# Attention scores from four float32r products, two heads side by side in TensorE's row halves, in place of six bf16 products

## The chip, the cores and the metric

One NeuronCore of one Trainium2 chip. The metric is the device time of one launch in microseconds (us); below, the median of three runs. TensorE ("PE") multiplies matrices, ScalarE ("ACT") does exponentials, VectorE ("DVE") and GpSimd ("POOL") do elementwise work, SyncE ("SP") issues nearly all DMAs.

## The reference, cut to what matters

Thirty-two images, each with 77 text tokens. The image becomes 729 patch tokens of width 192 (a convolution with 16x16 patches at stride 8), a class token is put in front and the text behind: N = 807 tokens. Then one transformer block: layer norm, attention with 12 heads of width 16, a projection, a second layer norm and a soft mixture of experts.

```python
qkv = x @ qkv_w.T + qkv_b                       # N x 576: q, k, v of 12 heads, 16 wide
attn = einsum('bhnd,bhmd->bhnm', q, k) * 16 ** -0.5
attn = softmax(attn, axis=-1)
out = einsum('bhnm,bhmd->bhnd', attn, v)
```

All of it is float32. Per image the scores are 12 matrices of 807 x 807.

## The kernel before, in words

The kernel works on one image after the other, and three images overlap. In step i the attention of image i runs, image i+1 is prepared (patches, layer norm, q, k and v) and image i-1 is finished (projection, experts, output). Names used below: N = 807, NP = 808, HF = 404 (half the tokens), NT = 7 token tiles of 115 (TS) or 117 (TL, the last).

**Attention in quarters.** A step has 84 quarters, numbered q. The 12 heads are 3 groups of 4; a *unit* is one group and one token tile (21 units); a *quarter* is one head j of a unit. In quarter (unit, j), the PE program (`step` of `@block.tensor`) issues

- a *score pair*, `scores` (matmul on L484): head j, one unit ahead. Stationary operand is a tile of Ks (98 rows x 115 keys), moving operand is Qs (98 rows x 404 queries), once for each half of the queries, into two PSUM banks of `ps_s`;
- in j = 1 and 2 a *weighing*, `weigh` (L500): four float32 matmuls, one per head of the unit, 17 columns of v as stationary operand and 404 columns of `probs` as moving one. They lie in four column tiles of the array (`tile_position=(0, 32 * j)`);
- in the 45 quarters that the table `FILLS` lists, a *fill*: one piece of another image's work, all in float32. Fills of kinds "conv", "xnT", "qk", "v" and "bound" prepare image i+1 through the PSUM bank `ps_a`; the others finish image i-1 through `ps_c`. The order is thus written out by hand, and each engine's program walks through the same quarters.

ACT takes the exponential of each pair (`exps`, L574, 808 columns) as soon as it is there. `ps_s` is double: pair n waits until exponential n-2 is done. In quarter 80 each engine reads a flag from memory and branches on it; the branch with `maxima` isn't taken with this data.

**How the scores keep float32's accuracy.** q and k are split into three bf16 parts each (high, middle, low). Of the nine products of parts the six largest are kept: 6 x 16 = 96 contraction rows a head (`KB = 6`, `Q_PARTS`, `K_PARTS`), and two rows more for a shift (zero unless `maxima` runs; Ks holds ones there, set once). All four heads of a group stand in the same 98 partitions, one after the other in the free dimension.

**Making the parts.** Six "qk" fills (q = 36, 39, 42, 45, 49, 52) compute q and k transposed, three chunks of 128 rows in two halves. Each is drained by ACT (`copy_qk`, L591: adds the bias, writes `f`, frees `ps_a`). DVE then writes the high part (L711), takes the largest absolute value for the flag (L712) and subtracts (L715, `r`). POOL writes middle and low (`split`, L1035 and L1038). SP writes a chunk's three parts to `scr_parts` in device memory (`write_parts`, L268) and later loads each head group back with 12 DMAs, one per block of 16 rows of Qs and of Ks (`load_group`, L276), and one for the shift rows (`load_shift`). Group 1 is loaded at the start of the step that uses it, group 2 after a third of it, group 0 of the next image after two thirds; the scores of the next image's first unit wait for it in quarter 80.

Of the kernel before, what the change touches and what calls it, by code (L numbers as in the profile page):

```python
# [28 lines left out]
BF16 = mybir.dt.bfloat16  # L29
# [18 lines left out]
KB = 6  # L48
KR = KB * HD
KS = KR + 2  # L50
# [3 lines left out]
Q_PARTS = (0, 0, 1, 1, 0, 2)  # L54
K_PARTS = (0, 1, 0, 1, 2, 0)
# [12 lines left out]
    hi_ready=6, r_ready=6, mid_ready=3, parts_ready=3, parts_written_0=16, parts_written_1=16, parts_written_2=16,  # L68
    group_loaded_0=192, group_loaded_1=192, group_loaded_2=192, m_loaded=384, shift_written=16,
    shift_loaded_0=16, shift_loaded_1=16, shift_loaded_2=16, s_filled=84, exp_done=84, pv_done=42,  # L70
# [10 lines left out]
def early_fusion(nc, B, t, scr_parts, scr_shift, out):  # L81

    with ExitStack() as ctx:
# [9 lines left out]
        setup_done = ctx.enter_context(nc.semaphore("setup_done"))  # L93

# [54 lines left out]
        shift = sb("shift", [NH, 2, NP], BF16)  # L149
# [72 lines left out]
        def _(sp):  # L222
# [56 lines left out]
            def load_shift(g, half):  # L279
                sp.dma_start(Qs[KR:KS, half], scr_shift[:, 4 * g:4 * g + 4])\  # L280
                    .then_inc(sem[f"shift_loaded_{g}"], 16)
# [12 lines left out]
            def send_shift(a, half):  # L294
                sp.wait_ge(sem["shift_ready"], upto("shift_ready", a, 1))
                sp.dma_start(scr_shift.rearrange("s h n -> h s n"), shift[:]).then_inc(sem["shift_written"], 16)
                sp.wait_ge(sem["shift_written"], upto("shift_written", a, 16))
                load_shift(0, half)
# [12 lines left out]

            sp.wait_ge(setup_done, 1)
# [3 lines left out]
            def step(i, prep, att, fin, parity, ahead=True):  # L316
                if att:
# [3 lines left out]
                    sp.wait_ge(sem["shift_written"], upto("shift_written", i, 16))  # L321
                    load_group(1, 1 - parity, "group_loaded_1")
                    load_shift(1, 1 - parity)
# [4 lines left out]
                if att:  # L328
# [3 lines left out]
                    load_shift(2, parity)  # L332
                if prep:
                    write_parts(i + 1, 1 - parity)

                    sp.wait_ge(sem["s_filled"], upto("s_filled", i, 56))
                    for c in range(3):
                        sp.wait_ge(sem[f"parts_written_{c}"], upto(f"parts_written_{c}", i + 1, 16))
                    load_group(0, 1 - parity, "group_loaded_0")
                if prep:  # L340
# [5 lines left out]
                    with sp.Else():  # L346
                        sp.sem_inc(sem["m_loaded"], PER["m_loaded"])
                        sp.dma_start(scr_shift, t["no_shift"]).then_inc(sem["shift_written"], 16)
                        sp.dma_start(Qs[KR:KS, 1 - parity], t["no_shift"][:, 0:4]).then_inc(sem["shift_loaded_0"], 16)
# [16 lines left out]
        def _(pe):  # L366
# [108 lines left out]
            def scores(b, unit, j, half):  # L475
# [4 lines left out]
                if tile == 0 and j == 0:  # L480
                    pe.wait_ge(sem[f"group_loaded_{g}"], upto(f"group_loaded_{g}", b, 192))
                    pe.wait_ge(sem[f"shift_loaded_{g}"], upto(f"shift_loaded_{g}", b, 16))
# [22 lines left out]
            def maxima(a, half):  # L505

                pe.wait_ge(sem["group_loaded_0"], upto("group_loaded_0", a, 192))
                for head in range(NH):
                    g, j = divmod(head, 4)
                    if j == 0 and g:  # L510
                        pe.wait_ge(sem["m_loaded"], upto("m_loaded", a, 192 * g))
                    at = half if g == 0 else 1 - half
                    for tile in range(NT):
# [5 lines left out]
                        for hf in range(2):  # L519
                            lo = hf * (HF - 1)  # L520
                            last = mm(ps_s[0:TL, n % 2, hf, 0:HF], Qs[0:KR, at, j, TS * tile:TS * tile + TL],
                                      Ks[0:KR, at, j, lo:lo + HF], start=True, stop=True)
# [42 lines left out]
        def _(act):  # L565
            def exps(b, unit, j, half):
# [7 lines left out]
                nc.scalar.activation(probs[0:m, (half + unit) % 2, j].rearrange("p (a n) -> p a n", a=2),  # L574
# [10 lines left out]

            def copy_qk(a, k, half):
                c, hf = divmod(k, 2)
# [531 lines left out]
```

## Time and profile before

| | |
|---|---|
| median of 3 runs | 4133.36 us (4129.53 to 4142.29) |
| span of the profiled execution | 4141.0 us |
| PE busy (matmuls) | 3957.9 us, 96% |
| weight loads | 2144.0 us, 52% |
| ACT busy | 2512.1 us, 61% |
| DVE busy | 1871.2 us, 45% |
| POOL busy | 494.8 us, 12% |
| DMA | 249.45 MB, mean 60 GB/s |

For the profiled execution no time beside its span was recorded; the span is 7.6 us above the median of the three runs and within their range. Busy shares are averages. Matmuls are pipelined, so that a record of a matmul is longer than the distance to the next one: how long a matmul holds the engine is read from the chain, or from start to start. A float32 matmul leaves two records in the trace (the weighing of four matmuls is "x8"), a bf16 one leaves one. The trace lists each matmul's weight load as a record of its own (PEld).

### The profile page before, as it was taken

Reading aid. Unit: us, or ns where it says so; the run is one execution under the profiler, and the core shown is the slowest. Engines: PE = TensorE matmul, PEld = TensorE weight load, DVE = VectorE, ACT = ScalarE, POOL = GpSimd, SP = SyncE. Lnnn points to the kernel's source line nnn. Section 1 sums busy time; section 2 is a strip of 40 time slices with the busy share of each in tenths; the row PEclk is TensorE's granted clock in tenths of the full one; section 3 lists DMA queues with packets and bytes.
Section 4 is the critical chain, followed back from the end, with each engine's and each line's share of the span. In section 5 each row is a group of like instructions: output and inputs, shape, how many; then the busy total and the mean of one; then the engine's idle time right before and its main releaser. Section 6 shows DMA issues by size and latency. Waiting matters only on the chain.

```text
span 4141.0 us, 78186 instructions
## 1 busy us (share of the span) xinstructions
PE 3957.9 (96%) x25984; PEld 2144.0 (52%) x25984; DVE 1871.2 (45%) x5500; ACT 2512.1 (61%) x3297; POOL 494.8 (12%) x357
## 2 busy tenths in 40 slices
PE   5999999999999999999999999999999999999996
PEld 3455555555554555555555545555545555545543
DVE  3354444444444444445444444544444444444433
ACT  0666666665666665666656566656566655666672
POOL 1111011111011110111110111110111101111100
PEclk6999999999999999999999999999999999999996
DMA  3322323232323232322223232323232223232220
GB/s 81 63 65 59 63 58 67 56 70 54 68 51 74 56 70 54 69 50 68 62 55 63 54 70 56 73 52 67 52 73 56 67 57 67 52 72 58 50 44 13
DMA packets 153753, 249.45 MB, mean 60 GB/s; under 512 B 24891, under 2 KB 127593, under 8 KB 153205
## 3 DMA queue, kind: packets, MB, share of 16 engines
q1 hardware_dynamic: 153204, 242.51, 27.9%
q8 instruction: 299, 4.90, 0.6%
q14 instruction: 250, 2.04, 0.2%
HBM read 163.01 MB, written 80.65 MB: 59 GB/s over the span
## 4 chain that ended last, share of the span: by engine, by line
PE 94%; issue 2%; ACT 2%; DVE 1%; SPq 0%; DMA 0%; POOL 0%; POOLq 0%; DVEq 0%; ACTq 0%
PE ps_o L500 27%; PE ps_s L484 27%; PE ps_a L380 8%; PE ps_a L399 7%; PE ps_c L425 4%; PE ps_a L383 4%; PE ps_a L413 3%; PE ps_c L438 2%; PE ps_c L471 2%; PE ps_c L458 2%; PE ps_c L432 2%; PE ps_a L392 1%; ACT probs L574 1%; PE ps_c L448 1%; PE ps_c L442 1%
## 5 line engine op out<-in xcount | busy, mean ns | idle before, releaser
L574 ACT ACTIVATE probs<-ps_s 115x808 f32<-115x808 f32 (+1 forms) x2688 | 2202.2, 842 | 1303.8 <-PE ps_s L484 1300.6
L484 PE MATMUL ps_s<-Qs,Ks 98*115 98x404 bf16 (+1 forms) x5376 | 1400.9, 356 | 93.5 <-issue 74.3
L500 PE MATMUL ps_o<-probs,v 115*17 115x404 f32 (+1 forms) x10752 | 1231.2, 528 | 0.9 <-ACT probs L574 0.9
L484 PEld LDWEIGHTS ps_s<-Qs,Ks 98*115 98x115 bf16 (+1 forms) x5376 | 606.5, 135 | 900.6 <-issue 551.5
L500 PEld LDWEIGHTS ps_o<-probs,v 115*17 115x17 f32 (+1 forms) x10752 | 181.4, 96 | 433.2 <-issue 413.2
L380 PE MATMUL ps_a<-w_conv_sb,xa_sb 128*108 128x192 f32 (+1 forms) x1792 | 360.4, 347 | 26.8 <-DVE h L697 18.4
L380 PEld LDWEIGHTS ps_a<-w_conv_sb,xa_sb 128*108 128x108 f32 (+1 forms) x1792 | 305.0, 181 | 104.0 <-DVE h L697 62.3
L399 PE MATMUL ps_a<-xnT,w_qk_sb 96*128 96x404 f32 x768 | 314.0, 532 | 4.5 <-ACT f L591 3.5
L1035 POOL TENSOR_TENSOR parts<-r,const 128x808 bf16<-128x808 f32 x96 | 168.6, 1756 | 1180.2 <-DVE r L715 1180.2
L711 DVE CAST parts<-f 128x404 bf16<-128x404 f32 x192 | 99.6, 519 | 428.8 <-ACT f L591 428.8
L1024 POOL TENSOR_TENSOR ve<-mv,const 117x7 f32<-117x7 f32 x32 | 6.7, 208 | 2104.2 <-DVE mv L767 2104.2
L591 ACT ACTIVATE f<-ps_a,b_qk_sb 128x404 f32<-128x404 f32 x192 | 114.0, 594 | 221.1 <-PE ps_a L399 220.9
L697 DVE TENSOR_TENSOR h<-ps_a,pos_sb 108x192 f32<-108x192 f32 (+1 forms) x224 | 79.8, 356 | 332.5 <-PE ps_a L383 329.0
L399 PEld LDWEIGHTS ps_a<-xnT,w_qk_sb 96*128 96x128 f32 x768 | 137.0, 193 | 146.9 <-issue 80.8
L861 DVE TENSOR_TENSOR h<-ps_c,h 117x384 f32<-117x384 f32 (+1 forms) x128 | 65.0, 508 | 296.0 <-PE ps_c L425 296.0
L383 PE MATMUL ps_a<-w_conv_sb,xb_sb 128*108 128x192 f32 (+1 forms) x896 | 190.3, 337 | 0.0
L425 PE MATMUL ps_c<-w_p_sb,oT 128*117 128x192 f32 x896 | 177.6, 339 | 9.2 <-DVE oT L845 7.2
L413 PE MATMUL ps_a<-w_v_sb,xnT 96*117 96x192 f32 (+1 forms) x896 | 172.2, 332 | 2.6 <-DVE v L734 1.3
L425 PEld LDWEIGHTS ps_c<-w_p_sb,oT 128*117 128x117 f32 x896 | 148.3, 185 | 45.2 <-issue 23.5
L1038 POOL TENSOR_TENSOR parts<-r,parts 128x808 bf16<-128x808 f32 x96 | 165.3, 1722 | 7.5
L888 DVE SCALAR_TENSOR_TENSOR y<-ps_c,crec,h 117x192 f32<-117x192 f32 x224 | 84.1, 411 | 179.5 <-PE ps_c L471 179.5
L413 PEld LDWEIGHTS ps_a<-w_v_sb,xnT 96*117 96x117 f32 (+1 forms) x896 | 153.6, 184 | 10.3 <-DVE v L734 2.3
(119 smaller groups left out, 3405.4 us busy)
## 6 DMA issues: line engine op xcount, KB each, us to landing
scr_parts<-parts SPq DMA_DIRECT2D x96, 606.0 KB, 3.0
Qs<-scr_parts SPq DMA_DIRECT2D x576, 101.0 KB, 3.8
Ks<-scr_parts SPq DMA_DIRECT2D x576, 101.0 KB, 4.9
xa_sb<-in_x SPq DMA_DIRECT2D x32, 756.0 KB, 4.8
out<-y SPq DMA_DIRECT2D x32, 486.0 KB
xb_sb<-in_x SPq DMA_DIRECT2D x64, 189.0 KB, 5.1
out<-y SPq DMA_DIRECT2D x32, 60.8 KB
scr_shift<-in_no_shift SPq DMA_DIRECT2D x32, 37.9 KB, 2.2
```

The costliest lines, as they stand in the source:

```text
L380: last = mm(o, xa[:, dc, G * (r0 + dr):G * (r0 + dr + g)], w_conv[:, q], start=(q == 0), stop=False)
L383: last = mm(o, xb[:, G * (r0 + dr):G * (r0 + dr + g)], w_conv[:, 4 + dr], start=False, stop=(dr == 1))
L399: last = mm(bank[:, 0:HF], w_qk[:, kk, 128 * c:128 * c + 128], xnT[0:96, kk, hf * HF:hf * HF + HF], start=(kk == 0), stop=(kk == 1))
L413: last = mm(bank[0:TL, n * D:n * D + D], xnT[0:kp, kk, TS * tile:TS * tile + TL], w_v[0:kp, kk], start=(kk == 0), stop=(kk == 1), skip_gro ...
L425: last = mm(bank[0:TL, n * D:n * D + D], oT[:, slab, TS * tile:TS * tile + TL], w_p[:, slab], start=(slab == 0), stop=(slab == 1), skip_gr ...
L484: last = mm(ps_s[0:rows(tile), n % 2, hf, 0:HF], Ks[:, (half + g) % 2, j, TS * tile:TS * tile + rows(tile)], Qs[:, (half + g) % 2, j, hf * ...
L500: last = mm(ps_o[32 * j:32 * j + HD + 1, hf, 0:HF], v[0:m, half, tile, 4 * g + j], probs[0:m, (half + unit) % 2, j, hf * HF:hf * HF + HF], ...
L574: nc.scalar.activation(probs[0:m, (half + unit) % 2, j].rearrange("p (a n) -> p a n", a=2), ps_s[0:m, n % 2, :, 0:HF], ACT.Exp).then_inc(s ...
L591: nc.scalar.activation(f[:, (half + c) % 2, hf * HF:hf * HF + HF], ps_a[:, 0:HF], ACT.Identity, bias=b_qk[:, c:c + 1])\
L711: V.tensor_copy(parts[:, buf, 0, cols], f[:, buf, cols]).then_inc(sem["hi_ready"], 1)
L1035: G_.tensor_tensor(parts[:, buf, 1], r[:, buf], const[:, 6, 0:1].to_broadcast([128, NP]), ALU.add)\
L1038: G_.tensor_tensor(parts[:, buf, 2], r[:, buf], parts[:, buf, 1], ALU.subtract)\
```

## The change

Each of q and k is split into two float32r parts (high and low; a write to a float32r tile rounds) in place of three bf16 ones. All four products are kept: 64 contraction rows a head (`KB = 4`). Two heads of a group stand in partitions 0 to 63 and 64 to 127. A score pair is now two heads and one half of the queries, in place of one head and both halves: stationary operands of 64 x 115 and moving ones of 64 x 404, one in each row half of the array, each with a bank of its own. There are as many matmuls, exponentials and quarters as before. ACT writes a pair's result to the same half of two heads in `probs`.

The shift rows take the last two of the 64: there the low part of q times the low part of k is left out for two of the 16 dimensions in the branch with `maxima`. In the branch taken, these rows hold the low parts as the others do; they pass through a small tensor `scr_tail` of their own. DVE makes both parts directly from PSUM (two instructions, then the maximum), ACT's `copy_qk` and POOL's `split` are gone, and so are the tiles `f` and `r`. A group is loaded with 20 DMAs (16 blocks and 4 tails), and `write_tail` is a new DMA from device memory to device memory behind the three of `write_parts`. The two DMAs of zeros in the branch taken are gone.

```diff
-KB = 6
+KB = 4
 KR = KB * HD
-KS = KR + 2
+KT = KR - 2
-Q_PARTS = (0, 0, 1, 1, 0, 2)
-K_PARTS = (0, 1, 0, 1, 2, 0)
+Q_PARTS = (0, 0, 1, 1)
+K_PARTS = (0, 1, 0, 1)
...
-        f = sb("f", [128, 2, NP])
-        r = sb("r", [128, 2, NP])
-        parts = sb("parts", [128, 2, 3, NP], BF16)
-
-        Qs = sb("Qs", [KS, 2, 4, NP], BF16)
-        Ks = sb("Ks", [KS, 2, 4, NP], BF16)
+        parts = sb("parts", [128, 2, 2, NP], F32R)
+        whole = parts[:].bitcast(F32)
+
+        Qs = sb("Qs", [128, 2, 2, NP], F32R)
+        Ks = sb("Ks", [128, 2, 2, NP], F32R)
...
+                        sp.wait_ge(sem["group_loaded_1"], upto("group_loaded_1", a, 0))
                         sp.wait_ge(sem["group_loaded_2"], upto("group_loaded_2", a, 0))
-                    sp.wait_ge(sem["parts_ready"], upto("parts_ready", a, c + 1))
-                    sp.dma_start(scr_parts[128 * c:128 * c + 128], parts[:, (half + c) % 2])\
+                    sp.wait_ge(sem["a_drained"], upto("a_drained", a, a_nth["qk", 2 * c + 1]))
+                    sp.dma_start(scr_parts[128 * c:128 * c + 128], whole[:, (half + c) % 2])\
                         .then_inc(sem[f"parts_written_{c}"], 16)
 
+            def write_tail(a):
+
+                for c in range(3):
+                    sp.wait_ge(sem[f"parts_written_{c}"], upto(f"parts_written_{c}", a, 16))
+                rows_of = scr_parts.rearrange("(h d) s n -> h d s n", d=HD)
+                sp.dma_start(scr_tail, rows_of[:, HD - 2:HD, 1]).then_inc(sem["tail_written"], 16)
+
+            def load_tail(g, half, signal):
+
+                for which, dst in ((0, Qs), (1, Ks)):
+                    src = scr_tail[NH * which:NH * which + NH].rearrange("(g a p) d n -> g p d a n", a=2, p=2)
+                    for p in range(2):
+                        sp.dma_start(dst[64 * p + KT:64 * p + KR, half].bitcast(F32), src[g, p])\
+                            .then_inc(sem[signal], 16)
+
             def load_group(g, half, signal):
 
                 for first, dst, which in ((0, Qs, Q_PARTS), (D, Ks, K_PARTS)):
-                    src = scr_parts[first:first + D].rearrange("(h d) s n -> d h s n", d=HD)
-                    for b, part in enumerate(which):
-                        sp.dma_start(dst[HD * b:HD * b + HD, half], src[:, 4 * g:4 * g + 4, part])\
-                            .then_inc(sem[signal], 16)
...
+                    src = scr_parts[first:first + D].rearrange("(g a p d) s n -> g p s d a n", a=2, p=2, d=HD)
+                    for p in range(2):
+                        for b, part in enumerate(which):
+                            n = HD if b < KB - 1 else HD - 2
+                            at = 64 * p + HD * b
+                            sp.dma_start(dst[at:at + n, half].bitcast(F32), src[g, p, part, 0:n])\
+                                .then_inc(sem[signal], 16)
+                load_tail(g, half, signal)
...
-                for hf in range(2):
-                    last = mm(ps_s[0:rows(tile), n % 2, hf, 0:HF],
-                              Ks[:, (half + g) % 2, j, TS * tile:TS * tile + rows(tile)],
-                              Qs[:, (half + g) % 2, j, hf * HF:hf * HF + HF], start=True, stop=True)
+                a, hf = divmod(j, 2)
+                for p in range(2):
+                    last = mm(ps_s[0:rows(tile), n % 2, p, 0:HF],
+                              Ks[64 * p:64 * p + 64, (half + g) % 2, a, TS * tile:TS * tile + rows(tile)],
+                              Qs[64 * p:64 * p + 64, (half + g) % 2, a, hf * HF:hf * HF + HF], start=True, stop=True)
                 last.then_inc(sem["s_filled"], 1)
...
-                nc.scalar.activation(probs[0:m, (half + unit) % 2, j].rearrange("p (a n) -> p a n", a=2),
+                a, hf = divmod(j, 2)
+                nc.scalar.activation(probs[0:m, (half + unit) % 2, 2 * a:2 * a + 2, hf * HF:hf * HF + HF],
                                      ps_s[0:m, n % 2, :, 0:HF], ACT.Exp).then_inc(sem["exp_done"], 1)
...
-                    V.tensor_copy(parts[:, buf, 0, cols], f[:, buf, cols]).then_inc(sem["hi_ready"], 1)
-                    V.tensor_reduce(top[:, c, hf:hf + 1], f[:, buf, cols], axis=AX.X, op=ALU.max,
-                                    apply_absolute_value=True)
+                    V.tensor_scalar(parts[:, buf, 0, cols], ps_a[:, 0:HF], b_qk[:, c:c + 1], None, ALU.add)\
+                        .then_inc(sem["hi_ready"], 1)
                     dve.wait_ge(sem["hi_ready"], upto("hi_ready", a, k + 1))
-                    V.tensor_tensor(r[:, buf, cols], f[:, buf, cols], parts[:, buf, 0, cols], ALU.subtract)\
-                        .then_inc(sem["r_ready"], 1)
+                    V.scalar_tensor_tensor(parts[:, buf, 1, cols], ps_a[:, 0:HF], b_qk[:, c:c + 1],
+                                           whole[:, buf, 0, cols], ALU.add, ALU.subtract)\
+                        .then_inc(sem["a_drained"], 1)
+                    V.tensor_reduce(top[:, c, hf:hf + 1], whole[:, buf, 0, cols], axis=AX.X, op=ALU.max,
+                                    apply_absolute_value=True).then_inc(sem["top_ready"], 1)
```

## Rows read from the trace of the kernel before

**Rows 1.** The page: busy time and instructions by engine; granted clock in 40 slices.

```profile
PE 3957.9 (96%) x25984; PEld 2144.0 (52%) x25984; DVE 1871.2 (45%) x5500; ACT 2512.1 (61%) x3297; POOL 494.8 (12%) x357
PEclk6999999999999999999999999999999999999996
```

**Rows 2.** The page: the chain that ended last, shares by engine and by line.

```profile
PE 94%; issue 2%; ACT 2%; DVE 1%; SPq 0%; DMA 0%; POOL 0%; POOLq 0%; DVEq 0%; ACTq 0%
PE ps_o L500 27%; PE ps_s L484 27%; PE ps_a L380 8%; PE ps_a L399 7%; PE ps_c L425 4%; PE ps_a L383 4%; PE ps_a L413 3%; PE ps_c L438 2%; PE ps_c L471 2%; PE ps_c L458 2%; PE ps_c L432 2%; PE ps_a L392 1%; ACT probs L574 1%; PE ps_c L448 1%; PE ps_c L442 1%
```

**Rows 3.** What PE waited for: us in total, times, longest us.

```profile
PE ps_s L484 <- issue: 74.3, 32, 2.9
PE ps_s L484 <- ACT probs L574: 15.2, 31, 0.9
```

**Rows 4.** Chain in order of time, 2019.8 to 2032.8 us: start us, us, what, records.

```profile
2021.10 0.48 PE ps_s L484 x2
2021.58 1.36 PE ps_a L399 x4
2022.94 0.69 PE ps_s L484 x4
2023.63 0.80 PE ps_o L500 x8
...
2025.72 1.55 PE ps_a L399 x4
2027.27 0.35 PE ps_s L484 x2
```

**Rows 5.** The same view, 2060 to 2076 us, around L471 with its 32 rows.

```profile
2061.29 0.83 PE ps_c L471 x4
2062.12 0.83 PE ps_s L484 x4
...
2065.52 1.31 PE ps_a L413 x8
```

**Rows 6.** Timeline, 2022.9 to 2025.9 us: start us, us, engine, line, what, records.

```profile
2023.47 2.32 ACT L574 ACTIVATE probs<-ps_s 115x808 f32<-115x808 f32 x3
...
2024.85 0.87 PE L500 MATMUL ps_o<-probs,v 115*17 115x404 f32 x8
```

**Rows 7.** Groups by shape: busy us, mean ns of one, idle before.

```profile
L574 ACT ACTIVATE probs<-ps_s 115x808 f32<-115x808 f32 x2304 | 1890.0, 842 | 1203.8 <-PE ps_s L484 1203.2
L715 DVE TENSOR_TENSOR r<-f,parts 128x404 f32<-128x404 f32 x192 | 109.1, 568 | 0.0
```

**Rows 8.** Chain, 0 to 115 us: the first image's parts, up to its first scores.

```profile
79.94 0.61 ACT f L591
...
81.99 1.54 POOL parts L1035
83.60 1.72 POOL parts L1038
85.34 2.84 DMA scr_parts<-parts
...
93.32 5.15 DMA Ks<-scr_parts
```

**Rows 9.** Timeline of SP, 50 to 110 us: issuing half a group's loads.

```profile
90.98 2.77 SPq L276 DMA_DIRECT2D Ks<-scr_parts  x6
```

**Rows 10.** Chain, 2000 to 2130 us: sixteen float32 records of 32 columns; quarter 80's wait.

```profile
2005.27 1.57 PE ps_c L438 x16
...
2076.19 2.21 issue
```

**Rows 11.** Two images: us, busy by engine, granted clock, DMA share, GB/s.

```profile
1080.00:1202.00 122.00, 120.94 (x824) 65.44 (x816) 58.32 (x175) 79.67 (x105) 15.42 (x11) 0.99 0.31 63
2078.00:2206.00 128.00, 127.22 (x825) 68.35 (x825) 58.09 (x171) 79.48 (x105) 15.42 (x11) 0.93 0.30 60
```

**Rows 12.** The same view, 3 us in the second of them.

```profile
2090.00:2093.00 3.00, 3.00 (x15) 1.93 (x8) 2.78 (x4) 1.25 (x2) 0.00 (x0) 0.50 0.81 151
```

More of the change, by code:

```diff
@@ L28 @@
 F32 = mybir.dt.float32
-BF16 = mybir.dt.bfloat16
+F32R = mybir.dt.float32r
 C, IMG, P, S, D = 3, 224, 16, 8, 192
@@ L78, with early_fusion @@
 START = dict(c_drained=1, out_written=1)
-def early_fusion(nc, B, t, scr_parts, scr_shift, out):
+def early_fusion(nc, B, t, scr_parts, scr_tail, scr_ones, out):
     with ExitStack() as ctx:
@@ L148, in early_fusion @@
         neg = sb("neg", [NH, NP])
-        shift = sb("shift", [NH, 2, NP], BF16)
+        shift = sb("shift", [NH, 2, NP], F32R)
         probs = sb("probs", [TL, 2, 4, NP])
@@ L295, in send_shift @@
                 sp.wait_ge(sem["shift_ready"], upto("shift_ready", a, 1))
-                sp.dma_start(scr_shift.rearrange("s h n -> h s n"), shift[:]).then_inc(sem["shift_written"], 16)
-                sp.wait_ge(sem["shift_written"], upto("shift_written", a, 16))
-                load_shift(0, half)
+                sp.dma_start(scr_tail[0:NH], shift[:].bitcast(F32)).then_inc(sem["shift_written"], 16)
+                sp.dma_start(scr_tail[NH:2 * NH], scr_ones).then_inc(sem["shift_written"], 16)
+                sp.wait_ge(sem["shift_written"], upto("shift_written", a, 32))
+                load_tail(0, half, "shift_loaded_0")
             def store(c):
@@ L310, in _ @@
             sp.sem_inc(sem["out_written"], START["out_written"])
+            sp.wait_ge(ones_made, 1)
+            for d in range(2):
+                sp.dma_start(scr_ones[:, d], neg[:]).then_inc(ones_written, 16)
             sp.wait_ge(setup_done, 1)
@@ L331, in step @@
                     load_group(2, parity, "group_loaded_2")
-                    load_shift(2, parity)
                 if prep:
                     write_parts(i + 1, 1 - parity)
+                    write_tail(i + 1)
                     sp.wait_ge(sem["s_filled"], upto("s_filled", i, 56))
-                    for c in range(3):
-                        sp.wait_ge(sem[f"parts_written_{c}"], upto(f"parts_written_{c}", i + 1, 16))
+                    sp.wait_ge(sem["tail_written"], upto("tail_written", i + 1, 16))
                     load_group(0, 1 - parity, "group_loaded_0")
@@ L520, in maxima @@
                             lo = hf * (HF - 1)
-                            last = mm(ps_s[0:TL, n % 2, hf, 0:HF], Qs[0:KR, at, j, TS * tile:TS * tile + TL],
-                                      Ks[0:KR, at, j, lo:lo + HF], start=True, stop=True)
+                            last = mm(ps_s[0:TL, n % 2, hf, 0:HF],
+                                      Qs[64 * p:64 * p + 64, at, pair, TS * tile:TS * tile + TL],
+                                      Ks[64 * p:64 * p + 64, at, pair, lo:lo + HF], start=True, stop=True)
                         last.then_inc(sem["m_filled"], 1)
@@ L584, in guess @@
                     nc.scalar.activation(rec[:], rec[:], ACT.Exp, scale=-1.0).then_inc(sem["o_guess"], 1)
-            def copy_qk(a, k, half):
-                c, hf = divmod(k, 2)
-                act.wait_ge(sem["a_filled"], upto("a_filled", a, a_nth["qk", k]))
-                if hf == 0:
-                    act.wait_ge(sem["r_ready"], upto("r_ready", a, 2 * (c - 1)))
-                nc.scalar.activation(f[:, (half + c) % 2, hf * HF:hf * HF + HF], ps_a[:, 0:HF], ACT.Identity,
-                                     bias=b_qk[:, c:c + 1])\
-                    .then_inc(sem["a_drained"], 1)
             GUESS = {0: (29, 32), 1: (57, 60), NG - 1: (0, 1)}
@@ L687, in _ @@
             dve.wait_ge(cls_placed, 32)
+            dve.wait_ge(ones_written, 32)
+            V.memset(neg[:], 0.0)
             def prepare(a, fill, half):
                 kind, k = fill
-                if kind != "qk":
-                    dve.wait_ge(sem["a_filled"], upto("a_filled", a, a_nth[fill]))
+                dve.wait_ge(sem["a_filled"], upto("a_filled", a, a_nth[fill]))
                 if kind == "conv":
@@ L804, in maxima @@
                 dve.wait_ge(sem["m_chain"], upto("m_chain", a, 2))
-                V.tensor_tensor(shift[:, 1], neg[:], shift[:, 0], ALU.subtract).then_inc(sem["shift_ready"], 1)
+                V.tensor_tensor(shift[:, 1], neg[:], shift[:, 0].bitcast(F32), ALU.subtract).then_inc(sem["shift_ready"], 1)
             def collect(b, g, hf):
@@ L1045, in step @@
                     layernorm1(i + 1)
-                    for c in range(3):
-                        split(i + 1, c, 1 - parity)
             step(-1, True, False, False, 1)
@@ L1063 @@
     inp = {k: np.asarray(v) for k, v in inputs.items()}
-    f32, bf16 = np.float32, mybir.dt.np(BF16)
+    f32 = np.float32
     B = inp["x"].shape[0]
@@ L1101 @@
         "b_up": np.repeat(inp["L0_ffn_b_up"], SLOTS, axis=0),
-        "no_shift": np.zeros((2, NH, NP), bf16),
         "minus_first": -np.tile(np.repeat([1.0, 0.0], HD), 4)[:, None].astype(f32),
```

51 lines of the change are left out of this document (20 added, 31 removed).

## The prediction

> **What bounds the kernel now.** I read the page's first two sections, then its chain, then the waits of PE, then the chain in order of time. PE has matmuls in flight 96% of the span; every other engine is under two thirds [rows 1]. That may hide waits, so the chain decides: 94% of it is PE, and weighing (L500) and scores (L484) take 27% each [rows 2]. PE hardly waits for others: 15.2 us in total for ACT; 74.3 us are quarter 80's flag, read from memory, which the change keeps [rows 3]. So the time is the sum of what PE issues, and what the change does is worth what it does to that sum.
>
> **A score pair now.** The chain gives start-to-start times. Two pairs behind a float32 fill take 0.69 us, one takes 0.35: a matmul of 404 columns costs 0.1725, a pair 0.345. Behind a weighing a pair takes 0.48. A qk fill takes 1.36 behind a pair, 1.55 behind a weighing [rows 4]. So there is a cost where the shape of the array's tiles changes: 0.135 into bf16 scores, 0.19 into a float32 fill. Row tiles show it too. L471 has 32 rows and takes 0.83 behind a pair; it is 4 records of 192 columns, and 8 such of L413 (96 rows) take 1.31, so 0.655 is its own time and 0.175 the change of shape. The two pairs behind it take 0.83, not 0.69: 0.14 again [rows 5]. Between a pair and a full-height float32 fill there is none of this, either way [rows 4]: same shape, and the next weights load beneath the running matmul.
>
> This is the point at which I leave the obvious reading ("the scores' matmuls halve"). After the change the scores have a shape that nothing else has, so that every border between scores and a fill becomes a change of shape.
>
> **The terms, per image.** I walk through the 84 quarters by the table of fills: 84 pairs in 71 unbroken runs; 33 runs begin behind a weighing or one of the 7 small fills (L448, L468, L406, L471 four times; by their operands I count them all like L471), 38 behind a full fill; 22 full fills stand directly behind a pair.
> - *Before*: 84 x 0.345 = 29.0 and 33 x 0.135 = 4.5: 33.5 us.
> - *Stream of a new pair.* Nothing here shows float32r. Bounds: a bf16 matmul (0.1725 for 404 columns) and a float32 one, of which each of two records takes 1.36 / 4 = 0.34 [rows 4]. [...] Are the two halves at work at once? Nearest row: the four column tiles of a weighing, eight records of 0.5 us each, are through in 0.87 us [rows 6], and 0.80 is the whole weighing [rows 4]. So tiles do run side by side, self-loading float32 ones too. I take one stream for both: 84 x 0.1725 = 14.5.
> - *Entering scores.* 71 changes of shape. Nearest for 4-byte weights is the fill's 0.19 [rows 4]; the low end is bf16's 0.135, and nothing at all if 64 rows aren't a change. I take 0.19: 13.5. The second half's weights I take as loading beside the first half's.
> - *Leaving scores.* Into weighings and small fills a change was paid before too. New are the 22 full fills: 22 x 0.19 = 4.2.
> - *After*: 32.2 us, 1.3 less. Over 32 images 42 us less.
>
> [...]
>
> **Off PE.** ACT: six copies an image go, and exponentials of 808 columns follow each other every (2.32 - 0.84) / 2 = 0.74 us: three take 2.32, one 0.84 [rows 6, 7]. A unit without fills would cost PE 0.71 + 0.36 + 2 x 0.80 = 2.67 and ACT 4 x 0.74 = 2.96, so there ACT becomes the later one; but the table leaves at most three quarters running without a fill, and the double `ps_s` carries over such a stretch. I count up to 1 us an image for it in the range, nothing in the sum. DVE: per fill a cast and a subtraction become two instructions reading PSUM, each about L715's 0.57 us [rows 7]; `ps_a` is free after 1.15 us instead of 0.6, and the next qk fill is three quarters (over 3 us) away. DVE is at 45%: nothing. POOL loses its two splits (1.54 and 1.72 us a chunk [rows 8]); only `write_parts` waited for them.
> SP: a group is 20 DMAs instead of 12. Six issue in 2.77 us [rows 9], so 9 us instead of 5.5, and the last landing takes 5 [rows 8]. Group 1 is issued at a step's start and needed 24 quarters later, group 2 likewise; group 0 is issued behind quarter 56 and needed in quarter 80: over 25 us each, nothing. In SP's queue the new waits (group 1's loads, the parts, the tail's own landing) stand before group 0's load, the flag and the store, which have the same 25 us; if that cover went, PE would stand in quarter 80 by as much as the load is late.
> *Without cover* is the first image. Its chain runs PE, ACT copy 0.61, DVE, POOL 1.54 and 1.72, write 2.84, loads with a last landing of 5.15 [rows 8]. There each of six fills holds `ps_a` 0.55 longer (3 us), the splits save 3.3, `write_tail` adds about 3 (as the write before it) and eight more issues 3.6: together 6 us more.
>
> **Sum.** 4141.0 (span) - 42 + 6 = 4105; the span is 7.6 above the median of the runs, so 4098 against their scale. I say **4100**.
>
> **The clock.** [...] One image took 122 us at a mean grant of 0.99, one 128 at 0.93 [rows 11]. How the stretches fall out after the change I can't derive; if images shift between these two, the total moves by some 70 us down or 140 up. That is in the range.
>
> **Rivals.**
> 1. *The second half's weights load behind the first half's, with PE standing* (slower). A float32 load of 117 columns passes every 1.57 / 16 = 0.10 us in L438, where 32 columns of stream can't be what holds it [rows 10]. Per run 0.10 more: 71 x 0.10 = 7.1, and in the 13 pairs that follow another, two loads (0.20) exceed the stream: 0.3. Per image +7.4, in total +237: **4335**. It decides from 1.3 / 71 = 0.02 us of exposed load a run. For it: one load at a time is what most rows show. Against it: eight loads of a weighing lie within what one takes.
> 2. *64 rows are no change of shape*, or it is hidden: 60 x 0.19 = 11.4 less an image: **3735**. Against it: rows 5, for 32 rows. For it: 64 is not 32.
> 3. *The halves don't overlap, or float32r takes two cycles a column*: 84 x 0.1725 = 14.5 more an image, +464: **4565**. For it: no row has a pair of row tiles or a float32r operand. That is also the case in which the change doesn't do what its description says.
> Within my own case a weight load as short as bf16's (0.135 for 0.19) gives 71 x 0.055 x 32 = 125 less: its own range is 3970 to 4200.
>
> **Chances.** My case 0.47, rival 1 0.22, rival 2 0.13, rival 3 0.13, something else (ACT binding, a late load) 0.05. This measurement can tell about 0.3% (12 us) from no change. My case is faster in four fifths, so faster 0.38 + 0.13 = 0.51, same 0.07, slower 0.42. The range 3730 to 4400 takes in all but rival 3 and a little more.
>
> **What would show it.** In the chain: a lone pair between weighings at 0.36 instead of 0.48 (0.46 by rival 1, 0.53 by rival 3); a qk fill behind a pair at 1.55 instead of 1.36 (still 1.36 by rival 2); three pairs in a row at 0.19 + 3 x 0.17. L484's share falls from 27% to about 26%, the fills' shares rise. The two matmuls of a pair start within 0.01 us of each other; 0.1 is rival 1, 0.17 rival 3. PE's waits for ACT over 60 us in total, or any wait for a DMA beyond the first image, would be wrong by my off-PE part.

## The result

The changed kernel takes 4368.34 us (median of 4 runs, 4337.01 to 4422.72) against 4131.44 (4 runs): a ratio of 1.054, 95% interval 1.049 to 1.059. By the medians it is slower by 237 us. Medians take in every run, while ratios, here and below, leave out the runs that came out over 1.5% above the fastest of their kernel (here the one of 4422.72 us). The forecast was 4100, faster. The value lies inside the stated range of 3730 to 4400 only because rival 1 (4335) had widened it, and it was not rival 1 that happened.

Cores view, the kernel before and then the changed one: span and mean granted clock of TensorE.

```profile
core 0: 4141.0 us, clock 0.948
```

```profile
core 0: 4370.0 us, clock 0.881
```

The page of the changed kernel: busy time by engine, granted clock, the chain by engine and by line, and the group of the scores.

```profile
PE 4145.8 (95%) x25984; PEld 2072.9 (47%) x25984; DVE 1928.6 (44%) x5500; ACT 2423.6 (55%) x3105; POOL 160.1 (4%) x165
PEclk6978998979889998898999987789898899979896
PE 89%; ACT 4%; issue 3%; DVE 2%; SPq 0%; DMA 0%; POOL 0%; ACTq 0%; POOLq 0%; DVEq 0%
L506 PE MATMUL ps_s<-Qs,Ks 64*115 64x404 f32 (+1 forms) x5376 | 1163.8, 456 | 124.0 <-issue 98.7
```

PE is as busy as before [rows 1], and it still waits for nobody (below). What differs is the clock row: before it has a 9 in every slice but the first and the last; now 7s and 8s stand among the 9s all along. The clock records of both traces (164 here, 68 before) are all at 1.0 or at 0.5 of full speed. So the mean gives the time spent at 0.5: 2 x (1 - 0.881) x 4370 = 1040 us, against 2 x (1 - 0.948) x 4141 = 431. That is 609 us more at half clock. If all of it had run twice as slowly, it would have cost 305 us.

Where it lies is seen by windows of one image (the trace's quarters 24 to 30 and 42 to 52, found by counting exponentials). The columns are: stretch, its length, busy us of PE, PEld, DVE, ACT, POOL with instructions, granted clock, DMA share, GB/s. The kernel before:

```profile
1878.10:1886.40 8.30, 8.30 (x74) 5.16 (x77) 4.25 (x13) 5.85 (x10) 0.00 (x0) 1.00 0.97 167
1900.80:1918.20 17.40, 17.40 (x124) 9.86 (x123) 6.80 (x15) 9.74 (x15) 7.20 (x4) 1.00 0.18 72
```

The changed kernel, the same quarters of one image:

```profile
1709.20:1719.70 10.50, 10.50 (x75) 6.28 (x77) 4.27 (x13) 5.90 (x9) 0.00 (x0) 0.78 0.94 162
1738.20:1765.50 27.30, 27.30 (x123) 13.76 (x116) 7.13 (x14) 8.23 (x11) 0.00 (x0) 0.57 0.15 61
```

The same matmuls take 27.3 us in place of 17.4. (This is one of the worse images; in others the fall is shorter or left out.) PE has a matmul in flight for the whole of both stretches: no idle time goes with this fall. Adding up the trace's clock records over 31 images, each fall counted whole in the quarter where it begins, gives at 0.5: from quarters 22 to 34 none before and 191 us after (14 images have such a fall); from 35 to 52 none before and 379 us after (25 images); around quarter 80's stall 266 us before and 311 after. So two new places make up nearly all of the difference. By the trace's gaps PE was without a matmul in flight for at most 0.2 us in the 10 us ahead of each of these 39 falls.

What PE does where the clock falls is in the chain of the changed kernel, 1735 to 1770 us:

```profile
1738.88 1.55 PE ps_a L419 x4
1740.43 0.37 PE ps_s L506 x2
1740.80 1.54 PE ps_c L468 x14
1742.34 0.95 PE ps_s L506 x3
1743.29 1.48 PE ps_o L522 x8
1744.77 2.99 PE ps_a L419 x4
1747.76 0.61 PE ps_s L506
1748.37 1.48 PE ps_o L522 x8
1749.85 2.38 PE ps_c L478 x14
```

Up to the fill L468 (disp: seven products with only 32 moving columns each, fourteen records) the rows have their full-clock lengths; behind it everything is long: a qk fill 2.99 instead of 1.55, a weighing 1.48 instead of 0.80, a lone pair 0.61 instead of 0.37. In the kernel before the same fill takes 1.55 us (L448), and the clock stays:

```profile
1903.48 1.55 PE ps_c L448 x14
```

### The profile page after: what moved, and what is told of

Its sections match the earlier page's. It is cut to its first block, busy times and chain, and to the rows that moved or that the text cites. A ratio compares the mean times of both kernels' runs of the same rounds, so it can differ in the third digit from the quotient of the medians.

```text
span 4370.0 us, 78081 instructions
## 1 busy us (share of the span) xinstructions
PE 4145.8 (95%) x25984; PEld 2072.9 (47%) x25984; DVE 1928.6 (44%) x5500; ACT 2423.6 (55%) x3105; POOL 160.1 (4%) x165
## 4 chain that ended last, share of the span: by engine, by line
PE 89%; ACT 4%; issue 3%; DVE 2%; SPq 0%; DMA 0%; POOL 0%; ACTq 0%; POOLq 0%; DVEq 0%
PE ps_o L522 26%; PE ps_s L506 21%; PE ps_a L419 8%; PE ps_a L400 8%; PE ps_c L445 4%; PE ps_a L403 3%; ACT probs L599 3%; PE ps_a L433 3%; PE ps_c L458 3%; PE ps_c L478 3%; PE ps_c L491 2%; PE ps_c L452 2%; PE ps_a L412 2%; PE ps_c L468 1%; PE ps_c L462 1%
## 5 line engine op out<-in xcount | busy, mean ns | idle before, releaser
L522 PE MATMUL ps_o<-probs,v 115*17 115x404 f32 (+1 forms) x10752 | 1325.3, 568 | 0.9 <-ACT probs L599 0.9
L506 PE MATMUL ps_s<-Qs,Ks 64*115 64x404 f32 (+1 forms) x5376 | 1163.8, 456 | 124.0 <-issue 98.7
L506 PEld LDWEIGHTS ps_s<-Qs,Ks 64*115 64x115 f32 (+1 forms) x5376 | 487.3, 186 | 1164.9 <-issue 768.2
L419 PE MATMUL ps_a<-xnT,w_qk_sb 96*128 96x404 f32 x768 | 377.7, 622 | 10.4 <-DVE parts L726 7.0
L400 PEld LDWEIGHTS ps_a<-w_conv_sb,xa_sb 128*108 128x108 f32 (+1 forms) x1792 | 288.6, 178 | 123.0 <-DVE h L710 63.5
L723 DVE TENSOR_SCALAR parts<-ps_a,b_qk_sb 128x404 fp32r<-128x404 f32 x192 | 122.6, 638 | 430.0 <-PE ps_a L419 430.0
L419 PEld LDWEIGHTS ps_a<-xnT,w_qk_sb 96*128 96x128 f32 x768 | 154.8, 224 | 203.0 <-issue 133.9
L748 DVE COPY v<-ps_a 117x384 f32<-117x384 f32 (+1 forms) x128 | 65.0, 508 | 209.7 <-PE ps_a L433 207.4
L845 DVE TENSOR_TENSOR den<-den,rec 128x808 f32<-128x808 f32 x96 | 95.2, 992 | 130.2 <-ACT rec L609 130.2
L403 PEld LDWEIGHTS ps_a<-w_conv_sb,xb_sb 128*108 128x108 f32 (+1 forms) x896 | 149.7, 174 | 2.0
```

What stands on the lines that cost most here:

```text
L400: last = mm(o, xa[:, dc, G * (r0 + dr):G * (r0 + dr + g)], w_conv[:, q], start=(q == 0), stop=False)
L403: last = mm(o, xb[:, G * (r0 + dr):G * (r0 + dr + g)], w_conv[:, 4 + dr], start=False, stop=(dr == 1))
L419: last = mm(bank[:, 0:HF], w_qk[:, kk, 128 * c:128 * c + 128], xnT[0:96, kk, hf * HF:hf * HF + HF], start=(kk == 0), stop=(kk == 1))
L506: last = mm(ps_s[0:rows(tile), n % 2, p, 0:HF], Ks[64 * p:64 * p + 64, (half + g) % 2, a, TS * tile:TS * tile + rows(tile)], Qs[64 * p:64 ...
L522: last = mm(ps_o[32 * j:32 * j + HD + 1, hf, 0:HF], v[0:m, half, tile, 4 * g + j], probs[0:m, (half + unit) % 2, j, hf * HF:hf * HF + HF], ...
L723: V.tensor_scalar(parts[:, buf, 0, cols], ps_a[:, 0:HF], b_qk[:, c:c + 1], None, ALU.add)\
```

## The experiments

The theory after the first look (theory 1 in the expectations, "density"): the clock falls in these two stretches because the change leaves the array streaming for less of the time there. Busy in the trace is not streaming: in the disp fill above, PE is recorded busy for 1.61 us and weight loads cover 1.50 of them, while fourteen records of 32 columns are an estimated 0.38 us of stream, by the 0.34 us that a record of 404 columns takes [rows 4].

```profile
1740.72 1.50 PEld L468 LDWEIGHTS ps_c<-diag,lT 32*117 32x117 f32 x14 [0.19 <-issue]
1740.72 1.61 PE L468 MATMUL ps_c<-diag,lT 32*117 32x32 f32 x14
```

The change halves the streaming of a score pair (its two matmuls start 0.003 us apart, below) and adds changes of shape (0.19 us each into a qk fill, below), and in the two stretches with fills of 32-column matmuls (logits in quarters 27 and 29, disp and xt in 43, 46 and 47) it now falls. Rivals: float32r operands or row halves are granted less as such; PE waits more.

**Wider short matmuls.** The three short kinds get 96 moving columns in place of 32, the rest useless. Apart from setting the added columns once, nothing else is touched.

```diff
-                            last = mm(bank[0:TL, tile * NS:tile * NS + NS], x2T[:, kk, TS * tile:TS * tile + TL],
-                                      slots[:, kk], ...
+                            last = mm(bank[0:TL, tile * NS:tile * NS + 3 * NS], x2T[:, kk, TS * tile:TS * tile + TL],
+                                      slots_w[:, kk], ...
...
-                        last = mm(bank[0:96, 0:NS], x2[0:m, tile, 96 * k:96 * k + 96], disp[0:m, tile],
+                        last = mm(bank[0:96, 0:3 * NS], x2[0:m, tile, 96 * k:96 * k + 96],
+                                  disp_w[0:m, tile:tile + 3].rearrange("p t s -> p (t s)"),
...
-                        last = mm(bank[0:TL, tile * NS:tile * NS + NS], lT[:, TS * tile:TS * tile + TL], diag[:],
+                        last = mm(bank[0:TL, tile * NS:tile * NS + 3 * NS], lT[:, TS * tile:TS * tile + TL], diag_w[:],
```

> The changed kernel, with three kinds of short matmuls made wider and nothing else: L458's kind (logits), L468's (disp) and L478's (xt) move 96 columns in place of 32, the last 64 of them of no use (each next matmul overwrites them, or nobody reads them). A record of these kinds takes 0.10 or 0.085 us because of its weight load, and 96 columns in two cycles each are 0.08, so no time is added at the full clock. Theory 1 (density): the granted clock falls where the array streams for too small a share of the time, and the two new places of falls per image (quarters 22 to 34 and 40 to 52, 191 and 379 us at 0.5 in the changed kernel, none before) go; half of 570 us comes back: 4085 us, mean clock near 0.945, faster than the kernel before by 1%. Theory 2 (float32r or row halves as such are granted less) and theory 3 (waits of PE for others): nothing changes, 4370 us, mean clock 0.88.

Measured: 4124.05 us (10 runs), ratio to before 0.998 (0.995 to 1.001), clock 0.944. The clock came back by adding useless columns, and 244 us with it (230 by the two ratios to the kernel before). Cores, the page's clock row, and the two stretches in one image:

```profile
core 0: 4119.5 us, clock 0.944
PEclk6999999999999999999999999999999999999996
```

```profile
1872.10:1880.70 8.60, 8.60 (x75) 5.07 (x77) 4.28 (x13) 5.95 (x10) 0.00 (x0) 1.00 1.06 170
1895.30:1912.50 17.20, 17.20 (x123) 9.21 (x116) 7.18 (x15) 8.30 (x12) 0.00 (x0) 1.00 0.24 98
```

Both stretches are at 1.00, and the second takes 17.2 us. The total is 39 us above the 4085 expected; part of the error is in the expectation's "half of 570": at 0.5 a fill of short matmuls takes 2.38 us for 1.30 and a lone pair 0.61 for 0.37, not double, so the low clock had cost less than half its time. Nor was the widening free, as was expected (by rows 4's 0.34 us for 404 columns, 96 columns are an estimated 0.08, less than the 0.10 or 0.085 that a record of 32 took): it makes each such fill some 0.05 us longer, in either kernel. The fill of disp takes 1.60 us where it took 1.54 or 1.55, that of xt 1.36 where it took 1.30; by this, five fills an image are an estimated 8 us in all.

```profile
1897.93 1.60 PE ps_c L471 x14
1903.62 1.36 PE ps_c L481 x14
```

**The same columns in the kernel before** (the control).

> The kernel before with the same widened matmuls as wide_after: the control. It has no falls of the clock in quarters 22 to 52, so there is nothing to bring back. Theory 1: within 0.3% of the kernel before. Rival (the widening is worth something in itself, so that wide_after says nothing of the change's density): faster by several per cent.

Measured: 4130.58 us (10 runs), 0.997 (0.995 to 1.000), clock 0.954. So the columns are worth 0.3% (0.5% at most, by the interval) where these two stretches have no fall to prevent.

**Every pair twice in the two stretches**, in the changed kernel; another way to stream more, at a price.

```diff
-                for p in range(2):
+                for p in (0, 1) * (2 if 22 <= n - 4 < 30 or 40 <= n - 4 < 49 else 1):
```

> The changed kernel; in quarters 22 to 29 and 40 to 48 each score pair is computed twice into the same banks. That is 17 x 0.1725 x 32 = 94 us of work more. Theory 1 (density): the falls of the clock in these stretches go, as in wide_after, and about 250 us come back: 4200 to 4240 us, mean clock 0.94, faster than the changed kernel for doing more. Otherwise: 4460 us at 0.88.

Measured: 4227.28 us (4 runs), 1.020 (1.017 to 1.024) to before, 0.968 of the changed kernel's median, clock 0.942. More work is less time, and within the 4200 to 4240 expected. Falls that begin in quarters 22 to 52 take 20 us of its trace, in place of 570. Its pairs still lie in row halves, as wide_after's do, so row halves as such are not what the clock falls for. Against wide_after its profiled span is 4214.8 - 4119.5 = 95 us longer; the doubled pairs were reckoned at 94.

**The kernel before, thinned** in the same quarters: the second matmul of a pair left out.

```diff
-                for hf in range(2):
+                for hf in range(1 if 22 <= n - 4 < 30 or 40 <= n - 4 < 49 else 2):
```

> The kernel before, with the second matmul of the score pair left out in quarters 22 to 29 and 40 to 48 (17 of 84; half of the queries' scores there are stale). Nothing is float32r, nothing in row halves, and no shape changes are added. Theory 1 (density): work of 17 x 0.1725 x 32 = 94 us goes, but the clock falls in these two stretches as in the changed kernel, up to 285 us back: 4250 to 4320 us, slower for doing less, mean clock 0.89. Theories 2 and 3: 4040 us at a mean clock of 0.948.

Measured: 4166.17 us (10 runs), 1.006 (1.002 to 1.009), clock 0.926. The direction is theory 1's: 94 us of work less, and 27 us more than the 4139.18 of the kernel before on that chip. The size is not: 94 + 27 = 121 us came back where up to 285 were expected, and 4166 lies below the expected 4250 to 4320. By the clock records the falls came in quarters 35 to 52 only (157 us at 0.5), none in 22 to 34. So fewer streams alone make the clock fall, but less than the change does. That the change's added shapes make up the rest fits, but no run shows it by itself. Two stretches of one image:

```profile
1884.10:1891.50 7.40, 7.40 (x69) 4.59 (x73) 4.41 (x14) 5.74 (x9) 0.00 (x0) 1.00 1.10 151
1905.90:1926.60 20.70, 20.62 (x117) 10.97 (x110) 7.00 (x15) 9.79 (x14) 7.19 (x4) 0.77 0.15 61
```

The second takes 20.7 us with less to do, where the kernel before takes 17.4.

**Full height instead of row halves**, float32r kept.

```diff
-                              Ks[64 * p:64 * p + 64, (half + g) % 2, a, TS * tile:TS * tile + rows(tile)],
-                              Qs[64 * p:64 * p + 64, (half + g) % 2, a, hf * HF:hf * HF + HF], start=True, stop=True)
+                              Ks[:, (half + g) % 2, a, TS * tile:TS * tile + rows(tile)],
+                              Qs[:, (half + g) % 2, a, hf * HF:hf * HF + HF], start=True, stop=True)
```

> The changed kernel, but both matmuls of a score pair read all 128 rows (the two heads' products come out added, so heads aren't told apart; all times and counts stay). The operands stay float32r; the row halves and with them the changes of shape beside fills go, and each matmul streams alone. Sum by the rows of before: 84 x 0.345 + 33 x 0.19 = 35.3 us an image against 33.5 before, +58 us in all. Theory 1 (density): as dense as before, mean clock near 0.95, no falls in quarters 22 to 52: 4190 us. Theory 2 (float32r operands are granted less clock): mean clock 0.88, 4480 us.

Measured: 4191.3 us (4 runs), 1.016 (1.011 to 1.021), clock 0.972, higher than the kernel before's. So float32r as such is not granted less. That the time hit 4190 is luck: the sum was 87 us too low (worked out below), and the clock was better than assumed (234 us at 0.5, where the kernel before has 431).

**Row halves with bf16**, in the kernel before.

```diff
+                    part = slice(64 * hf, min(64 * hf + 64, KS))
...
-                              Ks[:, (half + g) % 2, j, TS * tile:TS * tile + rows(tile)],
-                              Qs[:, (half + g) % 2, j, hf * HF:hf * HF + HF], start=True, stop=True)
+                              Ks[part, (half + g) % 2, j, TS * tile:TS * tile + rows(tile)],
+                              Qs[part, (half + g) % 2, j, hf * HF:hf * HF + HF], start=True, stop=True)
```

> The kernel before (six bf16 products, 98 rows), but a score pair's first matmul reads rows 0 to 63 and its second rows 64 to 97, so that they lie in the array's two row halves as in the change (each half of the queries then lacks some of the products). Sum: 84 x 0.1725 + 71 x 0.135 + 22 x 0.19 = 28.3 us an image against 33.5, 166 us less in all at the same clock. Theory 1 (density): less streaming still than in the changed kernel, so falls in quarters 22 to 34 and 40 to 52 in most images, mean clock at most 0.89: 4230 to 4300 us. Theory 2 with float32r as the cause: mean clock 0.945, 3970 us. Theory 2 with row halves as the cause: falls everywhere, not only there.

Measured: 4213.52 us (4 runs), 1.018 (1.012 to 1.024), clock 0.886. The time is below the expected 4230 to 4300. The fall came without any float32r, and began where expected: 519 us at 0.5 in falls from quarters 35 to 52 (17 images), and 102 us in only two from 22 to 34. Some last until quarter 65. Full height with float32r keeps the clock, halves with bf16 lose it, so it is the halves; and since pad_after and wide_after have the clock back with the halves kept, it is by what the halves leave of streaming.

```profile
core 0: 4188.4 us, clock 0.972
```

```profile
core 0: 4234.8 us, clock 0.886
```

**Fewer changes of shape by order** (on wide_after): in quarters with j = 3 PE issues the fill ahead of the pair.

```diff
                     unit, j = divmod(q, 4)
+                    if q in FILLS and j == 3:
+                        fill(q, i, prep, fin, parity)
...
-                    if q in FILLS:
+                    if q in FILLS and j != 3:
+                        fill(q, i, prep, fin, parity)
```

> wide_after, and in every quarter with j = 3 and a fill PE issues the fill ahead of the score pair in place of behind it (the other engines' programs stay). The pair then joins the next quarter's pair, and changes of the array's shape go: 16 such fills an image, of which 4 full ones follow another fill directly (two changes less each) and 12 save one: 20 x 0.19 = 3.8 us an image, 122 in all. Theory 1 (PE's sum by changes of shape and a clock held by density): wide_after's 4120 less 100 to 122, 4000 to 4020 us, faster than the kernel before by 3%, mean clock 0.94. Rival (the later pair leaves ACT without work, and PE waits for exponentials instead): no gain, 4120 us, PE's waits for ACT over 100 us.

Measured: 4562.96 us (6 runs), 1.098 (1.093 to 1.102), clock 0.873: a bad miss. What PE waited for, in wide_order and then in wide_after:

```profile
PE ps_s L510 <- ACT probs L608: 193.4, 302, 1.9
```

```profile
PE ps_s L510 <- ACT probs L603: 11.8, 21, 0.8
```

The rival was right that ACT starves: PE's waits for exponentials rise by 180 us. On top, two fills of xt now stand side by side with no pair between, and falls from quarters 35 to 52 take 587 us at 0.5 in spite of the wider columns. The record doesn't divide the loss between the two.

**The same order in the kernel before.**

> The kernel before with the same new order of PE (fill ahead of the pair where j = 3). There a full fill and a pair have one shape, so no change of shape goes except beside small ones: where a weighing comes first, 0.19 into the fill takes the place of 0.135 into the scores. Theory 1: within 0.5% of the kernel before. Rival (the new order is good in itself, not for the changes of shape): as much faster as wide_order is over wide_after, 2 to 3%.

Measured: 4530.15 us (5 runs), 1.091 (1.086 to 1.096). Both the "within 0.5%" and the rival's gain are wrong. The order is harmful in either kernel: PE waits 132.3 us for exponentials here too, and falls from quarters 35 to 52 take 587 us at 0.5. Both figures are from the longest of its runs (4604.93 us at a clock of 0.888); the three shortest had 0.905 to 0.910, so that they lose less. A kernel with neither float32r nor row halves thus loses the clock in the same place. It doesn't bear out theory 1, though: here PE also stood idle for about 1.2 us in the 10 us ahead of most of these falls, and no run tells that from the thin fills.

**More work queued ahead of quarter 80's stall**: in both wide kernels the one-tile v fill and the two-tile one change places.

```diff
-                 59: ("cT", 1), 60: ("v", 1), 63: ("yt", 0), 64: ("bound", 0), 67: ("y", 0), 71: ("v", 2),
-                 72: ("y", 1), 76: ("y", 2), 79: ("v", 3), 83: ("y", 3)}
+                 59: ("cT", 1), 60: ("v", 1), 63: ("yt", 0), 64: ("bound", 0), 67: ("y", 0), 71: ("v", 3),
+                 72: ("y", 1), 76: ("y", 2), 79: ("v", 2), 83: ("y", 3)}
```

> wide_after, with two v fills changed over: the one-tile fill (0.65 us) in quarter 71, the two-tile one (1.31 us) in quarter 79. PE's program stalls in quarter 80 for a time that doesn't depend on the work queued ahead (the chain has 2.7 us of issue there), so 0.65 us more queued ahead of it shorten the idle time: 32 x 0.65 = 21 us. Theory 1 (the fall of the clock behind it comes from the array's idle and thin time): it also shortens or spares the 290 us at 0.5 that wide_after has there; if half of them go, 70 us more: 4030 to 4105 us, faster than the kernel before. Rival (the fall is tied to the branch, not to the idle time): 4103 us, as much time at 0.5 as in wide_after.

Measured: 4082.07 us (5 runs), 0.986 (0.983 to 0.989) to the kernel before, clock 0.953. This version is below both kernels, the kernel before by 1.4% and the changed one by 6.5%, and within the 4030 to 4105 expected. Against wide_after it gains 42 us: PE's issue waits fall from 100.4 us to 78.2, and the time at 0.5 around quarter 80 from 290 to 229 us by the clock records.

```profile
PE ps_s L510 <- issue: 78.2, 39, 3.0
```

> The same change over on the kernel before with the wide matmuls (wide_before). Theory 1: the same gain as late_after over wide_after, 21 to 90 us: 4040 to 4110 us. It tells what of the gain is the change's (float32r in row halves) and what is the order's: at the same arrangement the sum gives the changed kernel 36 us less at equal clock.

Measured: 4122.15 us (12 runs), 0.996 (0.994 to 0.998). Eight us better than wide_before, less than the 21 expected at least: its issue waits did not fall (75.4 us to 83.2), and the cause stays open. In this arrangement the changed kernel is faster than the other by 4122 - 4082 = 40 us.

## Why the prediction was wrong

**The clock was the step that failed.** The prediction left what the change does to it at nothing in the sum, and so forecast a faster kernel where the measured one is 5.4% slower. It allowed "70 us down or 140 up", from the two kinds of images in the trace of before, and put this into the range but not into the forecast. It looked at the clock behind quarter 80's stall alone, where it is at 0.50 with PE busy for 3.00 of 3.00 us [rows 12]. What it missed is that the change itself brings falls in places that had none, quarters 22 to 34 and 35 to 52, because PE streams for less of the time there. The runs show the price: 244 us, the difference between the changed kernel and wide_after. How much of it is the halved streaming and how much the added changes of shape isn't divided; thin_before, with the first alone, got part of it back. The signs were there: fills whose records are paced by weight loads, not by columns (1.57 / 16 = 0.10 us a record of 32 columns [rows 10], and 1.60 / 14 = 0.11 with 96 in wide_after), were read for rival 1 and never asked what they do to the clock once the scores between them get thin.

**The sum was nearly right.** With the time at 0.5 taken out, the change is worth about what it said. Wide_after's span less half its time at 0.5 (2 x 0.056 x 4119.5 = 461) is 3889; wide_before's is 4125.9 - 190 = 3936. That is 47 us less, against 42 - 6 = 36 forecast, and the medians of the late pair differ by 40. Taking half is rough, as the rows at 0.5 show, and the terms below came out at or above their forecast although the gain is larger, so a part of the agreement is luck. One figure doesn't follow from the prediction's own sum: it had the share of the scores in the chain fall from 27% to "about 26%", but 28.0 of some 128 us an image is 22%. The chain says:

```profile
PE ps_o L522 26%; PE ps_s L506 21%; PE ps_a L419 8%; PE ps_a L400 8%; PE ps_c L445 4%; PE ps_a L403 3%; ACT probs L599 3%; PE ps_a L433 3%; PE ps_c L458 3%; PE ps_c L478 3%; PE ps_c L491 2%; PE ps_c L452 2%; PE ps_a L412 2%; PE ps_c L468 1%; PE ps_c L462 1%
```

- *A stream of 0.1725 for both halves, one change of shape in and out.* The chain of the changed kernel, 1880 to 1905 us (start us, us, what, records), its rows at full clock:

```profile
1881.76 0.56 PE ps_s L506 x4
1882.32 0.80 PE ps_o L522 x8
1883.12 1.55 PE ps_a L419 x4
...
1893.32 0.37 PE ps_s L506 x2
1893.69 0.80 PE ps_o L522 x8
1894.49 0.37 PE ps_s L506 x2
...
1897.58 0.37 PE ps_s L506 x2
```

  A pair that stands alone takes 0.37 (forecast 0.36) whether a weighing or a fill is before it. Before it was 0.48 behind a weighing and 0.35 behind a fill [rows 4]. That is the trade in one row: 0.11 won there, 0.02 lost here.
- *Leaving scores costs a full fill 0.19.* In the same chain:

```profile
1895.66 0.37 PE ps_s L506 x2
1896.03 1.55 PE ps_a L419 x4
```

  A qk fill directly behind a pair takes 1.55; before it took 1.36 [rows 4]. So 64 rows cost a change of shape, and rival 2 falls. That it is the shape and not the type is shown by the two runs that change one alone. Full_height, float32r on all rows, has 1.36 behind a pair and 1.55 behind a weighing, and a pair takes 0.55 behind a weighing and 0.36 behind a fill: 0.19 into either. Bf16_halves has 1.55 behind a bf16 pair in row halves. Their chains, full_height first:

```profile
1805.58 0.55 PE ps_s L506 x2
1806.13 0.80 PE ps_o L522 x8
1806.93 1.55 PE ps_a L419 x4
...
1823.31 0.44 PE ps_s L506 x2
1823.75 1.36 PE ps_a L419 x4
1825.11 0.36 PE ps_s L506 x2
```

```profile
1811.87 0.31 PE ps_s L485 x2
1812.18 1.55 PE ps_a L399 x4
```

  Where the shape stays, the next weights load beneath the running matmul. In the kernel before, a pair's first load takes 0.13 us and starts with the last record, 0.50 us long, of the qk fill ahead; the two pairs behind it take 0.69, twice 0.345 with nothing added [rows 4]:

```profile
2022.44 0.50 PE L399 MATMUL ps_a<-xnT,w_qk_sb 96*128 96x404 f32 x1
```

```profile
2022.44 0.13 PEld L484 LDWEIGHTS ps_s<-Qs,Ks 98*115 98x115 bf16 x1
```

- *Rivals 1 and 3.* From start to start the two matmuls of a pair are 0.003 us apart at the median of all 2688 pairs. So are their weight loads. The second half's weights load beside the first's, and both stream together. The prediction put a new pair's stream at the lower of its two bounds, 0.1725; no row of before has a float32r matmul. In the changed kernel each leaves one record (x5376), as a bf16 one does, and a second pair in a run adds 0.2 us (two in a row take 0.56 and 0.58 in this chain). A bf16 matmul of 404 columns takes 0.1725 and a float32 record 0.34 [rows 4], so float32r streams near the pace of bf16. Rival 1's time was met by another cause: the value alone would have confirmed the wrong mechanism.
- *Float32r at full height* has a small surcharge that the sum hadn't: full_height's span less half its time at 0.5 is 4188.4 - 117 = 4071, 145 us above the same figure for the kernel before (4141 - 215 = 3926), where 58 was expected. The 87 us more are about 0.016 us for each of its 5376 matmuls. Its chain shows some 0.01 of it, a pair behind a fill at 0.36 and 0.37 where bf16 had 0.35:

```profile
1935.40 0.36 PE ps_s L506 x2
1940.58 0.37 PE ps_s L506 x2
```

  In row halves a second pair in a run adds 0.2 where 0.17 was forecast, so some of it is there too. Where the rest comes from stays open.
- *Off PE.* PE's waits show that little there matters:

```profile
PE ps_s L506 <- issue: 98.7, 41, 3.1
PE ps_s L506 <- ACT probs L599: 13.0, 21, 1.0
PE ps_s L506 <- DMA Ks<-scr_tail: 6.4, 1, 6.4
PE ps_a L419 <- DVE parts L726: 7.0, 5, 1.4
```

  Waits for ACT are 13.0 us (15.2 before [rows 3]). The one wait for a DMA is the first image's, on the tail. Its first scores start at 107.0 us; before the chain had them behind a load that ended at 98.5 [rows 8]: 8.5 us later, forecast 6. DVE's instruction for the high part took 0.64 us at the mean, not 0.57, and cost nothing. The 24 us more of issue waits around quarter 80 were not forecast, and the cause stays open; in late_after they are nearly gone (78.2 us, 74.3 before). The prediction put these waits down to the flag's read; in the trace of the changed kernel that read takes PE's sequencer 0.30 us, and the branch behind it, in all images but the first, 2.4 to 3.9 us.

## What to carry to other kernels

Where PE is the bound, count not only how long each matmul holds it but how much of that it streams: here a change that streams less lost 244 us by the clock and won some 40 by the sum, and the trace said "busy" all the same (95% of the span, 96% before). Look in the profile for stretches in which short matmuls stand together, and ask what stands between them; moving more columns beneath each weight load cost some 8 us here and won 244. A tile shape of its own for one kind of matmul cost 0.19 us here at each border with a full fill (1.55 for 1.36), so that packing two products side by side paid only where several stood in a row (two pairs behind a fill 0.56 for 0.69, less the 0.19 where a full fill follows) or had a border already (one pair 0.37 for 0.48).

## What the runs showed of the hardware

- The granted clock fell with PE busy for 10.5 of 10.5 and 27.3 of 27.3 us, to a mean of 0.78 and 0.57, behind fills of 32-column matmuls with row-half scores between them. It stayed up (1.00 in both stretches) when the fills moved 96 columns (wide_after), and falls that begin there take 20 us in place of 570 when the pairs were doubled (pad_after). In the 10 us ahead of each of the 39 falls of the changed kernel PE was without a matmul for at most 0.2 us.
- Row halves work side by side with float32r operands, starts 0.003 us apart, and with bf16 ones (bf16_halves, also 0.003). The change between 64 rows and the full array costs a float32 fill 0.19 us (1.55 for 1.36), as 32 columns did [rows 4]. What the array does in that time isn't told apart in the trace.
- Widening 32 moving columns to 96 cost a float32 fill of fourteen records 0.05 us (1.60 for 1.55, 1.36 for 1.30), and not three times the time.
